# A bottleneck block with two 1x1 convolutions: another order of its matmuls over the PSUM banks

**Trace summary.** How to read it: one execution, slowest core, us unless ns; L and a number is a source line. 1 busy time by engine, 2 the same in 40 slices (tenths; PEclk the granted TensorE clock), 3 DMA queues, 4 the chain that set the end, 5 groups by cost and what they waited for, 6 DMA issues and landing times.

```text
span 2152.1 us, 23257 instructions
## 1 busy us (share of the span) xinstructions
PE 2137.3 (99%) x9408; PEld 1768.4 (82%) x9408; DVE 1349.7 (63%) x2168; ACT 454.1 (21%) x605; POOL 12.1 (1%) x14
## 2 busy tenths in 40 slices
PE   7999999999999999999999999999999999999999
PEld 6888888888888888888888888888888888888887
DVE  6766556655666566656665566556665666566654
ACT  4312221122112221212122212221122212221210
POOL 2000000000000000000000000000000000000000
PEclk9999999999999999999999999999999999999999
DMA  8647758495685948858497474965868468674723
GB/s 197 119 97 93 118 83 93 97 95 107 89 97 99 107 86 93 101 107 89 94 91 124 79 96 95 91 110 91 95 103 103 89 93 105 101 89 93 98 40 79
DMA packets 1066939, 211.31 MB, mean 98 GB/s; under 512 B 1065296, under 2 KB 1065296, under 8 KB 1066832
## 3 DMA queue, kind: packets, MB, share of 16 engines
q1 hardware_dynamic: 1066688, 209.78, 66.9%
q10 hardware_dynamic: 144, 0.05, 0.0%
HBM read 107.00 MB, written 102.76 MB: 97 GB/s over the span
## 4 chain that ended last, share of the span: by engine, by line
PE 98%; DVE 1%; ACT 0%; DMA 0%; issue 0%; SPq 0%; ACTq 0%
PE o_ps L229 17%; PE o_ps L230 17%; PE o_ps L228 17%; PE y_ps L189 16%; PE y_ps L190 16%; PE y_ps L191 16%; DVE yd L353 0%; DVE yd L343 0%; DMA xs<-x_dram 0%; DVE x_lo L334 0%; ACT yd L273 0%; DVE d_lo L359 0%; ACT x_hi L264 0%; DVE xs L365 0%; DVE x_lo L329 0%
## 5 line engine op out<-in xcount | busy, mean ns | idle before, releaser
L353 DVE SCALAR_TENSOR_TENSOR yd<-yd,params 128x448 f32<-128x448 f32 (+2 forms) x1176 | 654.8, 611 | 0.0
L189 PE MATMUL y_ps<-x_hi,w_hi 128*128 128x512 f32 x1568 | 611.9, 390 | 11.0 <-DVE x_lo L329 6.8
L190 PE MATMUL y_ps<-x_lo,w_hi 128*128 128x512 f32 x1568 | 611.7, 390 | 0.0
L191 PE MATMUL y_ps<-x_hi,w_lo 128*128 128x512 f32 x1568 | 611.4, 390 | 0.0
L228 PE MATMUL o_ps<-d_hi,w_hi 128*128 128x512 f32 x1536 | 597.5, 389 | 0.0
L229 PE MATMUL o_ps<-d_lo,w_hi 128*128 128x512 f32 x1536 | 597.5, 389 | 0.0
L230 PE MATMUL o_ps<-d_hi,w_lo 128*128 128x512 f32 x1536 | 597.5, 389 | 0.0
L334 DVE TENSOR_TENSOR x_lo<-xs,x_hi 128x1024 fp32r<-128x1024 f32 x192 | 234.6, 1223 | 548.0 <-ACT x_hi L264 548.0
L365 DVE SCALAR_TENSOR_TENSOR xs<-o_ps,params,xs 128x512 f32<-128x512 f32 x392 | 291.9, 745 | 118.3 <-PE o_ps L230 118.3
L189 PEld LDWEIGHTS y_ps<-x_hi,w_hi 128*128 128x128 f32 x1568 | 295.3, 188 | 73.3 <-DVE x_lo L329 6.7
L191 PEld LDWEIGHTS y_ps<-x_hi,w_lo 128*128 128x128 f32 x1568 | 295.3, 188 | 61.4
(11 more groups left out here) (21 smaller groups left out, 74.4 us busy)
## 6 DMA issues: line engine op xcount, KB each, us to landing
xs<-x_dram SPq DMA_DIRECT2D x272, 256.0 KB, 5.3
out_dram<-xs SPq DMA_DIRECT2D x272, 256.0 KB, 4.4
xs<-x_dram SPq DMA_DIRECT2D x16, 240.0 KB, 4.1
out_dram<-xs SPq DMA_DIRECT2D x16, 240.0 KB, 5.5
xs<-x_dram SPq DMA_DIRECT2D x16, 224.0 KB, 4.3
out_dram<-xs SPq DMA_DIRECT2D x16, 224.0 KB, 5.7
xs<-x_dram SPq DMA_DIRECT2D x16, 208.0 KB, 4.1
out_dram<-xs SPq DMA_DIRECT2D x16, 208.0 KB, 5.9
```

The lines of the kernel that those rows point to most:

```text
L189: nc.tensor.matmul(y, hi, x_hi[:, k, :], start=(k == 0), stop=False)
L190: nc.tensor.matmul(y, hi, x_lo[:, k, :], start=False, stop=False)
L191: last = nc.tensor.matmul(y, lo, x_hi[:, k, :], start=False, stop=(k == KB - 1))
L353: nc.vector.scalar_tensor_tensor(d, yd[:, i, of], taps[:, i, tap:tap + 1], d, ALU.mult, ALU.add).then_inc(tap_done, 1)
```

**Timings so far.**

| what | value |
|---|---|
| median of three runs | 2154.4 us (2154.16 to 2154.97) |
| the profiled execution's own time | 2154.01 us |
| its span in the trace | 2152.1 us |
| granted TensorE clock, mean | 0.999 |
| TensorE matmul busy | 2137.3 us (99%), 9408 matmuls |
| TensorE weight loads busy | 1768.4 us (82%), 9408 loads |
| VectorE busy | 1349.7 us (63%) |
| ScalarE busy | 454.1 us (21%) |
| chain that ended last | TensorE 98%, VectorE 1% |

**Reference program.**

```python
y = jnp.einsum('nchw,oc->nohw', x, w1[:, :, 0, 0]) + b1[None, :, None, None]        # 1024 -> 512
z = y.reshape(B, T, IC, H, W).transpose(0, 3, 4, 2, 1).reshape(B * H * W, IC, T, 1)
out = _dwconv_t(z, wb1, bb1) + _dwconv_t(z, wb2, bb2) + _dwconv_t(z, wb3, bb3) + _dwconv_t(z, wb4, bb4)
out = out.reshape(B, H, W, IC, T).transpose(0, 4, 3, 1, 2).reshape(BT, IC, H, W)
out = jnp.einsum('nihw,oi->nohw', out, w2[:, :, 0, 0]) + b2[None, :, None, None]    # 512 -> 1024
return x + out
```

**Modification.** In conv1 the three products of a block were written one after the other into one bank; now each kind of product goes over the four banks before the next kind begins. In conv2 one output block took twelve matmuls into one bank; now two blocks take 24 matmuls in turn, into two banks. The numbers of matmuls, loads and waits stay the same. `conv1_last`, which runs for the last unit, is as it was.

```diff
                     for m in range(MB):
                         if k == 0 and v > 0:
                             pe.wait_ge(y_copied, MB * (v - 1) + m + 1)
-                        last = products1(v, k, m)
+                        nc.tensor.matmul(y_ps[m][:, 0:COLS], w1_hi[:, k, m, :], x_hi[:, k, :],
+                                         start=(k == 0), stop=False)
+                    for m in range(MB):
+                        nc.tensor.matmul(y_ps[m][:, 0:COLS], w1_hi[:, k, m, :], x_lo[:, k, :],
+                                         start=False, stop=False)
+                    for m in range(MB):
+                        last = nc.tensor.matmul(y_ps[m][:, 0:COLS], w1_lo[:, k, m, :], x_hi[:, k, :],
+                                                start=False, stop=(k == KB - 1))
+                        if k == KB - 1:
+                            last.then_inc(y_done, 1)
...
             def conv2(v, d_hi=d_hi, d_lo=d_lo):
-                for k in range(KB):
-                    if KB * v + k >= OB:
-                        pe.wait_ge(o_read, KB * v + k + 1 - OB)
-                    o = o_ps[k % OB][:, 0:COLS]
+                for k in range(0, KB, 2):
+                    both = (k, k + 1)
+                    o = {n: o_ps[n % OB][:, 0:COLS] for n in both}
                     for j in range(MB):
                         if v == 0 and k == 0:
                             pe.wait_ge(w2_lo_ready, j + 1)
                         if k == 0:
                             pe.wait_ge(d_lo_ready, MB * v + j + 1)
-                        hi, lo = w2_hi[:, j, k, :], w2_lo[:, j, k, :]
-                        nc.tensor.matmul(o, hi, d_hi[:, j, :], start=(j == 0), stop=False)
-                        nc.tensor.matmul(o, hi, d_lo[:, j, :], start=False, stop=False)
-                        last = nc.tensor.matmul(o, lo, d_hi[:, j, :], start=False, stop=(j == MB - 1))
-                    last.then_inc(o_done, 1)
+                        for n in both:
+                            if j == 0 and KB * v + n >= OB:
+                                pe.wait_ge(o_read, KB * v + n + 1 - OB)
+                            nc.tensor.matmul(o[n], w2_hi[:, j, n, :], d_hi[:, j, :], start=(j == 0), stop=False)
+                        for n in both:
+                            nc.tensor.matmul(o[n], w2_hi[:, j, n, :], d_lo[:, j, :], start=False, stop=False)
+                        for n in both:
+                            last = nc.tensor.matmul(o[n], w2_lo[:, j, n, :], d_hi[:, j, :], start=False,
+                                                    stop=(j == MB - 1))
+                            if j == MB - 1:
+                                last.then_inc(o_done, 1)
```

**Effect.** The edit hardly moved the run time (+0.19%).

The changed kernel takes 2158.28 us (median of 17 runs, 2157.62 to 2159.42) against 2154.4 us before (17 runs, 2153.28 to 2155.96). The ratio is 1.0019 with a 95% interval of 1.0011 to 1.0026: 3.9 us slower. That is just inside 0.2%, though the interval reaches past it.

The account below looks back on a forecast made before the run. The prediction took TensorE to set the time, busy for 99% of the span and carrying 98% of the chain of waits. Adding 2.0 us to 2154.4 gave 2156 us, rounded, range 2152.5 to 2159.

Parts of the forecast that it names:

- the sum of 2.0 us: Whole kernel: one wait of about 1.5 us in the second unit's conv1 plus about 0.5 us at the end.
- No gain from changing banks: TensorE, matmul to matmul: 0.225 us with and without a change of bank, so nothing expected from the new order.
- No new wait in each unit: conv2: both banks free at about 1026, third pair needs them at 1027.5; 1.5 us left, no wait of TensorE.
- The wait for the copies: Second unit's conv1: needs the banks at once while ScalarE's copies end later; TensorE waits about 1.5 us, once.
- The end: End of the kernel: the last two additions come together, about 0.5 us more.

**Why the prediction was right, and which terms were mis-sized.**

Forecast were 2156 us and no change beyond 0.2%; measured were 2158.28 us against 2154.4, a loss of 3.9 us or 0.19%. The time lay in the range. The sign and the place of the loss, the two ends of the kernel, were right, while the sum of 2.0 us was about half of it. Of its two terms one was absorbed and another loss of like size stood in its place, which is luck, and the other left out the stores.

**No gain from changing banks: right, and shown.** The forecast read from the rows of before that matmuls start equally far apart whether the bank changes or not. From the first matmul of the first conv2 to the last matmul of all, 9215 steps, the kernel before took 2088.73 us, the changed kernel 2088.73 us, and with the new order in only one convolution, or everywhere but at the two ends, it was the same to the last digit: 226.7 ns a step. The Trainium skill (TensorE: Matmul & The Clock Gate, section "A second HAM failure mode: psum-queue depth-cycling") tells of a bf16 kernel that cycles through PSUM banks and whose TensorE idles so often between groups that its clock swings between its two levels. This case's traces show neither the idling nor the swing: from 75 to 2000 us TensorE is busy without a gap, the granted clock is 1.00 and the count of matmuls 8494 in both kernels.

**No new wait in each unit: right.** Two blocks side by side come late to VectorE, and the forecast gave the third pair of blocks 1.5 us of slack; the trace after shows 1.8 us there, and in no unit a wait of TensorE for an output bank.

**The wait for the copies, forecast 1.5 us, once: it came, but it was not what cost time.** When the four hidden banks of the first unit finish together, ScalarE's copies come after conv1 instead of beside it. The second unit's conv1 did lose about 1.4 us (0.35 us on its first step and 1.07 us over the four after). But TensorE waits for VectorE twice shortly after, as it did before, so a delay ahead of these waits only makes them shorter. What counts there is VectorE's lag behind the later copies: those waits end only 0.83 and 0.79 us later, of which some 0.3 us is a later start of the whole execution. What the forecast did not have is the clock. It falls from 2.4 to 1.2 GHz once, behind one of these two waits. In the kernel before it fell behind the first and the loss went into the second wait; in the changed one it fell behind the second, and the same work took 7.22 us instead of 5.57. So the start cost 2.4 us between these two traces, and 3.0 to 3.5 us against the three other traces with the old order in the first unit's conv1. With the new order in conv1 alone the kernel took 2155.63 us, 1.7 us more than the 2153.96 of before on that chip (the interval reaches from no loss to 3.2 us), and its trace shows the same fall behind the second wait.

**The end, forecast 0.5 us: the term that was mis-sized most.** It was taken for two additions in a row, and that part was right: the last store is issued 0.44 us later. But the end measured 3.1 us in the trace, 4.2 to 7.3 us from the last matmul's start to the end, because not only the additions but the stores come in pairs, which the forecast left at nothing. The last store of 256 KB landed 2.6 us after its issue in the kernel before, 5.2 us after it in the changed one, which is the other 2.6 us. With the matmuls of before and only the last two stores issued together, the kernel was 2.6 us slower (2156.54 against 2153.96 us). With the new order in conv2 alone it was 2.0 us slower.

**The main cause of the measured outcome** is therefore that the change acts only at the two ends of the kernel: the last two stores follow each other closely and land late, and the first unit's hidden banks finish together. The two parts timed alone, 2.0 us (interval 0.4 to 4.3) and 1.7 us (none to 3.2), make 3.7 of the 3.9 us; which is the larger the times do not tell. With the old order put back only in the first unit's conv1 and the last unit's conv2 the kernel took 2153.73 us, 1.0000 times the time before (0.9991 to 1.0009).

Three things stay open. One is why the rate falls when a second store follows at once. Another is why the clock falls behind the second wait: it did so in both traces with the new order in the first unit's conv1 and in none of the four with the old one, but the length of the first wait does not decide it, for with the old order at the two ends alone that wait was as short (2.45 us) and the fall came behind it. The third is how often this happens in executions that were not profiled.

**What to carry to other kernels.**

Where one engine works back to back, read its step from start to start across the event that a change is about (here a change of bank); if the rows show the same step on both sides, the new order can only act through when results are finished. Then follow the finish times to both ends of the kernel, where nothing overlaps: two results that finish together put two transfers behind the last matmul. And ask of each new wait whether a later wait, which something else ends, takes it up. If an order is wanted in the middle for another reason, the first and the last unit can keep the old one, as they did here at no cost.

**What the runs showed of the hardware that was not expected.**

- The last store of 256 KB of the kernel before, in packets under 512 bytes, moved alone at about 220 GB/s and landed in 2.6 us. A second one issued 0.4 to 0.7 us after the first does not find that rate: after about 1.6 us the sum falls to between 70 and 118 GB/s, and the stores land in 4.6 to 5.4 us. The time to landing by itself does not show this: the last store but one of the kernel before moved as fast and as alone, and its landing is shown 4.2 us after its issue. The Trainium skill (DMA: Bandwidth & Descriptors, section "Specifications") asks for 512 bytes or more for the full rate, below which the engines read, modify and write; no run here varied the packet size, so it stays open whether that is why.
- A stretch at half the clock is worth nothing or 1.65 us, depending on whether a wait of TensorE follows it: in the kernel before it shortened the second wait from about 3.0 to 1.40 us, in the changed one nothing was left to shorten.
- At a granted clock of 2.4 GHz a matmul of 128x128 by 512 columns starts 226.7 ns after the one before, equal in all six kernels over 9215 steps. The Trainium skill (TensorE: Matmul & The Clock Gate, section "Back-to-back issue gap") gives about 216 ns for an isolated step of 512 columns and 131 ns for a sustained stream; neither is what these fp32r matmuls show, and the measurement decides.
